# One transformer layer on 8 cores: from equal shares with one program to unequal shares with four programs

## The edit

Each core of a sequence gets its own share and its own program. They own 11, 9, 7 and 5 tiles and have 0, 11, 20 and 27 prefix tiles, all of them real (the prefix input with its zeros is gone, and the whole sequence is the input). The number of expert blocks is 2 per own tile and 7, so 29, 25, 21 and 17. Of the six 2 MB weight pieces of an expert, the first 3, 4, 5 and 5 are converted ahead (42, 56, 70 and 70 converts) and gathered as bfloat16; the others are gathered from float32 in quarters. In three of the programs the attention's output stays in SBUF; the fourth stores and reloads it, as all did before. At the start each engine branches once on the core's number.

```diff
+OWN = (11, 9, 7, 5)
+PRE = (0, 11, 20, 27)
+NCONVP = (3, 4, 5, 5)
...
-NB = 23
-NW = 5
-NW2 = 4
-NCONV = (NE - 1) * NW * 2
+NBM = 2 * NTM + 7
+NW = 6
...
+    def role_program(r):
+        N, NPT = OWN[r], PRE[r]
+        NTT = NPT + N
+        ND = max(NPT, 1)
+        NB = 2 * N + 7
+        NCVP = NCONVP[r]
+        NCONV = (NE - 1) * NCVP * 2
+        G = {11: (4, 4, 3), 9: (3, 3, 3), 7: (4, 3), 5: (3, 2)}[N]
...
+        CONVERTS = ((4, 4, 4, 4, 4, 4, 4, 4), (6, 6, 7, 7, 7, 7, 7, 4), (8, 8, 9, 9, 9, 9, 9, 4), (0, 11, 11, 10, 10, 10, 10, 8))[r]
...
+        def wcount(b, c):
+            return 32 + (16 if c < NCVP else 64) * b
...
+            for p in range(1, NPAIR):
+                load_wq(p)
+                convert(CONVERTS[p - 1])
+                if p + 1 < NPAIR:
+                    load_wkv(p + 1)
...
+            for tt in range(N):
+                add_bout(tt)
+                if r < 3:
+                    convert((2, 2, 1)[r])
...
+            def gather_f(b, c, q):
+                i = (b * NF + c - NCVP) * 4 + q
+                po.indirect_dma_start(piece(c)[:, q * C:(q + 1) * C], None, d_w4,
+                                      bass.IndirectOffsetOnAxis(ap=s_widx4[:, i:i + 1], axis=0),
+                                      bounds_check=last_row4, oob_is_err=False).then_inc(d_w5[q] if c == 5 else d_w[c], 16)
+
+            def gather_w(b, c):
+                if c < NCVP:
+                    i = b * NCVP + c
+                    po.indirect_dma_start(piece(c), None, d_wb[0:(NE - 1) * NCVP * P, :],
+                                          bass.IndirectOffsetOnAxis(ap=s_widx[:, i:i + 1], axis=0),
+                                          bounds_check=last_row[r], oob_is_err=False).then_inc(d_w[c], 16)
+                else:
+                    for q in range(4):
+                        gather_f(b, c, q)
...
+    roles = [role_program(r) for r in range(4)]
...
+    for e, engine in enumerate((nc.sync, nc.gpsimd, nc.scalar, nc.vector, nc.tensor)):
+        number = engine.partition_id()
+        with engine.If(number % 4 < 2):
+            with engine.If(number % 4 < 1):
+                roles[0][e](engine)
+            with engine.Else():
+                roles[1][e](engine)
+        with engine.Else():
+            with engine.If(number % 4 < 3):
+                roles[2][e](engine)
+            with engine.Else():
+                roles[3][e](engine)
```

More of the change, by code:

```diff
@@ L15 @@
 P = 128
-NT = 8
-NPT = 24
-NTT = NPT + NT
+OWN = (11, 9, 7, 5)
+PRE = (0, 11, 20, 27)
+NCONVP = (3, 4, 5, 5)
+NDT = 27
+NTM = 11
+KX = NTM * P
 H = 16
@@ L201, in xr @@
[L201 to L221, removed]
@@ L257, in build_program @@
     g_xb = sem("g_xb")
[L260 to L280, removed]
@@ new lines, in units, with slots_after, qbank @@
+                if 4 <= t < 4 + NQ:
+                    seq.append(("q", t - 4))
+            return seq
+        def slots_after(p, unit):
+            kind, i = unit
+            if kind == "kv":
+                if i >= NPT:
+                    return [(p, i - NPT)]
+                return [(p - 1, N + i)] if p >= 1 and i < 4 else []
+            return [(p - 1, N + i)] if r == 0 and p >= 1 and i < 4 else []
+        def qbank(p, i):
+            return 2 if i % 2 and (r == 0 or p == 0) else 7
@@ new lines, in kvstep, with su, kvsl, kpsl @@
+        def kvstep(p, t):
+            return NTT * p + t
+        def su(p, t):
+            return (NTT - 1) * p + t
+        def kvsl(s, a, b):
+            base = (s % NKV) * 512
+            return s_kv[:, base + a:base + b]
+        def kpsl(m, hh):
+            base = (m % NKP) * 256 + hh * P
+            return s_kp[:, base:base + P]
+        def in_slot(j, lag):
+            c = j - lag
+            return c if 0 <= c < N else None
+        OPBANK = ((0, 1), (3, 7))
+        def sync_program(sp):
+            def load_x(n):
+                if xprev(n) is not None:
+                    sp.wait_ge(a_ln, xprev(n) + 1)
+                sp.dma_start(out=xtile(n)[:, :], in_=d_x[n * P:(n + 1) * P, :]).then_inc(d_xl[xbuf(n)], 16)
+            load_x(0)
+            sp.dma_start(out=s_sq[:], in_=d_sq).then_inc(d_id, 16)
+            for dst, src in ((s_pts[:], d_pts), (s_bq[:], d_bq),
+                             (s_slo[:], d_slopes.partition_broadcast(P)), (s_wgf[:], d_wg)):
+                sp.dma_start(out=dst, in_=src).then_inc(d_const, 16)
+            sp.dma_start(out=s_bkv[:], in_=d_bkv[0:1, :].partition_broadcast(P)).then_inc(d_bkvl, 16)
+            for n in range(1, NTT):
+                load_x(n)
+            sp.dma_start(out=d_meta, in_=d_minit[r]).then_inc(d_init, 16)
+            for p in range(1, NPAIR):
+                sp.wait_ge(v_kv, NTT * p)
+                sp.dma_start(out=s_bkv[:], in_=d_bkv[p:p + 1, :].partition_broadcast(P)).then_inc(d_bkvl, 16)
+                if r == 3:
+                    sp.wait_ge(a_o, N * p)
+                    sp.dma_start(out=d_aT[p - 1], in_=s_aTs[:]).then_inc(d_aTo, 16)
+            sp.wait_ge(p_q, NQ * NPAIR)
+            sp.dma_start(out=s_bout[:], in_=d_bout.partition_broadcast(P)).then_inc(d_boutl, 16)
+            if r == 3:
+                sp.wait_ge(d_aTo, 16 * (NPAIR - 1))
+                sp.wait_ge(p_kv, kvstep(NPAIR - 1, 20) + 1)
+                for p in range(NPAIR - 1):
+                    dst = s_aTa[:].rearrange("p (c h t) -> p c h t", c=N, h=H)[:, :, 2 * p:2 * p + 2, :]
+                    src = d_aT[p].rearrange("p (c h t) -> p c h t", c=N, h=2)
+                    sp.dma_start(out=dst, in_=src).then_inc(d_aTl, 16)
+            def load_xr(tt):
+                sp.dma_start(out=xr(tt)[:, :], in_=d_x[(NPT + tt) * P:(NPT + tt + 1) * P, :]).then_inc(d_xrl[tt % 3], 16)
+            sp.wait_ge(p_kv, NTT * NPAIR)
+            load_xr(0)
+            load_xr(2)
+            sp.wait_ge(v_kv, NTT * NPAIR)
+            sp.dma_start(out=s_rt[:], in_=d_rt).then_inc(d_rtl, 16)
+            sp.wait_ge(v_scm, N * NPAIR)
+            sp.dma_start(out=s_tri2[:], in_=d_tri).then_inc(d_rtl, 16)
+            sp.wait_ge(p_o, N * NPAIR)
+            load_xr(1)
+            for tt in range(N):
+                if 1 <= tt <= N - 3:
+                    sp.wait_ge(d_x1o[(tt - 1) % 3], 16 * ((tt - 1) // 3 + 1))
+                    load_xr(tt + 2)
+                rows = slice(tt * P, (tt + 1) * P)
+                sp.wait_ge(v_res, 2 * (tt + 1))
+                sp.dma_start(out=d_y[rows, :], in_=xr(tt)[:, :]).then_inc(d_x1o[tt % 3], 16)
+                sp.wait_ge(a_ln, NTT + tt + 1)
+                sp.dma_start(out=d_xn[rows, :], in_=xn(tt)[:, :]).then_inc(d_xno[tt % 2], 16)
@@ new lines, in pool_program, with load_wkv, load_wq, convert @@
+        def pool_program(po):
+            def load_wkv(p):
+                if p == 1 and r >= 2:
+                    po.wait_ge(a_ln, NTT)
+                elif p >= 2:
+                    po.wait_ge(p_kv, NTT * (p - 1))
+                for q in range(4):
+                    dst = s_wkv[:, (p % 2) * 8192 + q * 2048:(p % 2) * 8192 + (q + 1) * 2048]
+                    po.dma_start(out=dst, in_=d_wkv[p, :, q * 2048:(q + 1) * 2048]).then_inc(d_wkvl[p % 2][q], 16)
+            def load_wq(p):
+                if p == 0:
+                    po.wait_ge(v_set, 2)
+                    if r > 0:
+                        po.wait_ge(a_ln, 8)
+                else:
+                    po.wait_ge(p_q, NQ * p)
+                po.dma_start(out=s_wq[:], in_=d_wq[p]).then_inc(d_wql, 16)
+            done = 0
+            def convert(n):
+                nonlocal done
+                for i in range(done, min(done + n, NCONV)):
+                    if i >= 2:
+                        po.wait_ge(d_cv[i % 2], 16 * (i // 2))
+                    e, c, cs = 1 + i // 2 // NCVP, i // 2 % NCVP, slice(i % 2 * 2 * C, (i % 2 + 1) * 2 * C)
+                    dst, src = ((e - 1) * NCVP + c) * P, (e * NW + c) * P
+                    po.dma_start(out=d_wb[dst:dst + P, cs], in_=d_wffn[src:src + P, cs]).then_inc(d_cv[i % 2], 16)
+                done = min(done + n, NCONV)
+            def load_first(c):
+                if c == 5:
+                    for q in range(4):
+                        cs = slice(q * C, (q + 1) * C)
+                        po.dma_start(out=piece(5)[:, cs], in_=d_wffn[5 * P:6 * P, cs]).then_inc(d_w5[q], 16)
+                    return
@@ L437, in add_bout @@
-        def add_bout(tt):
-            po.wait_ge(d_xrl[tt % 3], 16 * (tt // 3 + 1))
-            po.tensor_tensor(xr(tt)[:, :], xr(tt)[:, :], s_bout[:], ALU.add).then_inc(g_xb, 1)
-        for c in range(3):
-            load_first(c)
-        po.wait_ge(d_boutl, 16)
-        po.wait_ge(d_init, 32)
-        po.wait_ge(d_initp, 16)
-        for tt in range(NT):
-            add_bout(tt)
-            if tt >= 3:
-                scatter_meta(tt - 3)
-        scatter_meta(NT - 3)
-        scatter_meta(NT - 2)
@@ new lines, in pool_program @@
+            load_wkv(0)
+            load_wq(0)
```

(227 more changed lines are left out.)

1811 lines of the change are left out of this document (793 added, 1018 removed).

## The computation

```
h  = x + LinearAttention(LayerNorm(x))     # 16 heads of 128, Wqkv [2048, 6144], Wout [2048, 2048]
y  = h + MoE(LayerNorm(h))                 # 8 experts, top 2, inner width 1024

LinearAttention, for each head with its slope s:
  o_i = sum over j <= i of exp(-s (i - j)) (q_i . k_j) v_j     # scanned in blocks, with a carried state S

MoE: top-2 logits of x @ w_gate, softmax over the two
  out = sum over the two experts of weight * (silu(x @ wi_0[e]) * (x @ wi_1[e])) @ wo[e]
```

## The kernel as it stood

| | |
|---|---|
| Device time, median of 3 | 1996.62 us (1988.96 to 2004.7) |
| Span of the profiled execution, slowest core (2) | 1990.9 us |
| Spans of the 8 cores | 1954.6, 1965.0, 1990.9, 1964.4, 1954.8, 1990.2, 1973.2, 1978.8 us |
| PE / DVE / ACT / POOL busy | 88% / 29% / 24% / 22% |
| `convert` DMAs | 70 of 1024 KB, median 18.8 us from issue to landing |
| `s_wi` gathers, landing | 7.1 us median |

### One profiled run, no edit

One profiled execution on the slowest core, in us unless ns is written; L12 is line 12 of the kernel. 1 busy time (PEld: TensorE's weight loads), 2 busy tenths in 40 slices (PEclk: granted clock), 3 DMA queues, 4 the chain that ended last, 5 costly groups with the idle time before them and its releaser, 6 DMA issues.

```text
span 1990.9 us, 27266 instructions; the slowest of 8 cores (1954.6 to 1990.9 us)
## 1 busy us (share of the span) xinstructions
PE 1756.9 (88%) x9509; PEld 858.8 (43%) x9672; DVE 574.7 (29%) x1250; ACT 484.0 (24%) x976; POOL 443.2 (22%) x459
## 2 busy tenths in 40 slices
PE   2899799999999999999999977864799888788897
PEld 1455344544445445444454433432344343344443
DVE  3787322323213223132132233462011111011111
ACT  4776321222212222222122212331011111011111
POOL 0000100000000000000001012324355554455454
PEclk9899899999999999999999988986899989899999
DMA  7664789798896996969929999846878898899620
GB/s 179 202 216 175 126 110 111 130 112 117 126 111 103 117 127 96 111 87 134 111 63 144 170 168 188 185 127 117 245 168 251 225 248 197 258 245 263 159 45 1
DMA packets 72466, 301.96 MB, mean 152 GB/s; under 512 B 31574, under 2 KB 32086, under 8 KB 48224
## 3 DMA queue, kind: packets, MB, share of 16 engines
q0 software_dynamic: 59888, 233.56, 67.3%
q1 hardware_dynamic: 12448, 66.65, 11.0%
HBM read 625.58 MB, written 139.67 MB: 384 GB/s over the span
## 4 chain that ended last, share of the span: by engine, by line
PE 64%; DMA 26%; issue 3%; DVE 3%; ACT 3%; POOL 1%; SPq 0%; DVEq 0%; POOLq 0%; ACTq 0%
PE pb L1029 35%; PE pb L1236 12%; DMA s_wi<-wbd,s_widx 11%; PE pb L1115 6%; PE pb L1253 5%; DMA wbd<-wffn_im 4%; DMA y<-s_xr 3%; DMA s_wo<-wout 2%; DMA s_xi<-xp 2%; DVE s_stat L719 1%; PE pb L1131 1%; ACT s_xh L562 1%; DMA s_mt<-metad,s_midx 1%; PE pb L1006 1%; PE pb L1040 1%
## 5 line engine op out<-in xcount | busy, mean ns | idle before, releaser
L1029 PE MATMUL pb<-s_wkv,s_xT 128*128 128x512 bf16 x3995 | 908.7, 381 | 5.7 <-issue 0.4
L1029 PEld LDWEIGHTS pb<-s_wkv,s_xT 128*128 128x128 bf16 x4096 | 392.7, 98 | 431.4 <-issue 9.0
L1236 PE MATMUL pb<-s_wi,s_xgT 128*128 128x512 bf16 x1447 | 342.5, 396 | 75.8 <-DMA s_wi<-wbd,s_widx 72.9
L752 DVE TENSOR_TENSOR s_kv<-pb,s_bkv 128x512 bf16<-128x512 f32 x256 | 176.8, 691 | 607.3 <-PE pb L1040 381.8
L1236 PEld LDWEIGHTS pb<-s_wi,s_xgT 128*128 128x128 bf16 x1472 | 147.7, 101 | 267.4 <-issue 110.7
L579 ACT ACTIVATE s_kp<-s_kv,s_rs 128x128 bf16<-128x128 bf16 x248 | 99.6, 402 | 537.3 <-DVE s_kv L752 537.0
L398 POOL DMA_DIRECT2D wbd<-wffn_im x70 | 36.4, 520 | 612.1 <-DMA wbd<-wffn_im 576.8
L1253 PE MATMUL pb<-s_wo,s_inT 128*128 128x512 bf16 x714 | 161.7, 379 | 8.3 <-DVE s_yb L983 4.5
L969 DVE TENSOR_TENSOR s_inter<-s_silu,pb 128x512 bf16<-128x512 bf16 x46 | 29.5, 683 | 416.7 <-ACT s_silu L685 416.7
L1131 PE MATMUL pb<-s_wo,s_aTr 128*128 128x512 bf16 x436 | 108.4, 406 | 17.2 <-DVE s_xr L861 11.0
L1115 PE MATMUL pb<-s_xT,s_wq 128*128 128x512 bf16 x512 | 117.0, 383 | 6.7 <-DMA s_wq<-wq_im 6.7
(11 more groups left out here) (124 smaller groups left out, 1163.7 us busy)
## 6 DMA issues: line engine op xcount, KB each, us to landing
wbd<-wffn_im POOLq DMA_DIRECT2D x70, 1024.0 KB, 18.8
s_xi<-xp SPq DMA_DIRECT2D x24, 1024.0 KB, 5.6
s_wkv<-wkv_im POOLq DMA_DIRECT2D x32, 512.0 KB, 11.7
s_wq<-wq_im POOLq DMA_DIRECT2D x8, 1024.0 KB, 12.4
s_xi<-xs SPq DMA_DIRECT2D x8, 1024.0 KB, 5.8
s_wo<-wout POOLq DMA_DIRECT2D x16, 512.0 KB, 36.2
s_xr<-xs SPq DMA_DIRECT2D x8, 1024.0 KB, 13.3
s_wi<-wffn_im POOLq DMA_DIRECT2D x8, 1024.0 KB, 13.2
```

Source lines behind the costliest of these rows:

```text
L752: ve.tensor_tensor(kvsl(s, 0, 512), pbank(s % 2), s_bkv[:], ALU.add).then_inc(v_kv, 1)
L1029: mm = te.matmul(pbank(s % 2), s_xT[:, t * C + ch * P:t * C + (ch + 1) * P], s_wkv[:, w0:w0 + 512], start=(ch == 0), stop=(ch == NCH - 1))
L1236: mm = te.matmul(pbank(i), lhs, s_wi[:, ch * C + i * 512:ch * C + (i + 1) * 512], start=(ch == 0), stop=(ch == NCH - 1))
```

## Forecast, written ahead of the run

TensorE was taken to bound the attention and most of the expert stage, with the slowest of four programs counting. Savings per core gave spans of about 1660 to 1750 us; 20 us for DMA on the slowest gave 1770, range 1725 to 1850.

## Timing with the edit

The kernel now needs 7.6% less time.

The changed kernel takes 1842.5 and 1843.38 us; three more runs, in which cores of a die were slowed (1884.76, 2003.83 and 2016.45 us), are left out of the comparison, as such runs are of the experiments below. The ratio to the kernel before is 0.924 with an interval of 0.9185 to 0.930: faster by 7.6%. The forecast was 1770 us, a ratio of 0.887, so about two thirds of the forecast gain came (7.6% of 11.3%).

The account below looks back on a forecast made before the run.

Parts of the forecast that it names:

- That the kernel gets faster, and why: Whole kernel: shares now differ and the slowest of four programs counts; faster by over 1% had chance 0.95.
- An expert block at 22.2 us: Expert stage: an undisturbed block takes 22.2 us, so 6 blocks fewer save the fourth core 133 us.
- The projection stage: Fourth core, projection: an own tile costs near 20 us, so 3 fewer save 55 to 60 us.
- The attention of the fourth core: Attention: same 32 tiles but 3 fewer own tiles, saving 8 x 9 = 73 us.
- a slot: Attention: about ten small matmuls near 0.15 us each, priced at 1.5 us per pair.
- the third core: Savings of 181 us in attention, plus 20, plus 44: 245 us in all, ending about 1725 to 1750 us.
- the query units: Attention: a query tile was priced at 117.0 / 64 = 1.8 us per pair.
- The 20 us added for the DMA: Slowest span: 20 us added because DMA, with dearer expert changes, eats into the gain.
- The branch, a few us once: The branch was forecast to cost a few us once.
- The way to be slower, float32 gathers stalling the second core: Expert stage: seven changes each stall about 55 us, giving 2005 us; slower by over 1% had chance 0.03.
- The second core: 885 us attention, 180 projection, 555 expert blocks plus 107 to 150 at expert changes: about 1740 us.
- The first core: 630 us attention, 210 projection, 644 plus 180 in the expert stage: about 1660 us.

## Review

### Why the prediction was right in its direction and 73 us too low

- **That the kernel gets faster, and why: right.** The time was expected to fall because the slowest core does less. It fell from 1996.6 us to 1842.5 and 1843.4 us, a ratio of 0.924. The main cause is the expert blocks: the core that sets the end computes 17 blocks of 128 rows where every core computed 23, and its expert stage went from 611 to 491 us. With 23 blocks put back on the fourth core alone, that stage took 621 us again and the kernel 1961 us, 1.2% below the kernel before on the same chip. On this core the projection stage gave another 84 us, and the attention took 67 us back.
- **An expert block at 22.2 us: right.** Six blocks less were forecast at 133 us. Six empty blocks added back cost 129.5 us, and the stage itself gave 120 us, while its waits for gathered bfloat16 weights grew from 62 to 83 us: the seven changes of expert stay, with fewer blocks between them.
- **The projection stage: gain under-sized.** 55 to 60 us were forecast for three own tiles. The stage went from 210 to 125 us, by 84 us. Part of that goes with the wait for the attention's output ahead of it: with that wait cured the stage took 139 us, so 71 us is the gain of the tiles. The forecast divided 173 us by eight tiles, counted from 1192 us, but on the core that it was read from the first projection matmul had come at 1159 us.
- **The attention of the fourth core: this is the step that failed.** It was to be 73 us shorter; measured to the first projection matmul it was 67 us longer. The work did shrink, by less than forecast. In the kernel before, a tile of keys and values takes 3.57 us from start to start (330.11 to 333.68 us), and 4.01 us (359.75 to 363.76 us) with a slot, the small matmuls that belong to an own tile, behind it. So a slot adds about half a microsecond, not the 1.5 us that came from adding up overlapping small matmuls. By its own prices the forecast should have had 9.9 us per pair and 79 us, where it wrote 9 and 73 (and 21.4 for the third core, where it wrote 22.6). Over the same four pairs, one took 131.4 us before and 124.8 us without its pause, 6.6 us less where 9 were forecast; with both waits below cured, the first projection matmul came 47 us earlier than before (1110.7 for 1158.0 us). The sign was turned by two waits that the forecast didn't hold.
- **Wait one, the bias (63 us).** The change moves the queries of a pair from ahead of its keys and values into the middle, on all cores with a prefix. In the kernel before, four query units of about 4 us hid the load of the pair's bias, which can be issued only after the last tile of the pair before. In the kernel after, VectorE waited 75.1 us for it in 7 pairs and TensorE 46.1 us, and the matmuls after a pause ran slower, at a granted clock of 0.58 over 9 us: 5.53 us for sixteen instead of 3.45. With a second bias buffer alone the pair fell from 134.1 to 124.8 us and the kernel to 1775 to 1785 us. The forecast priced the query units by their count and didn't ask what they hid.
- **Wait two, the reload of the attention's output (57.5 us).** The fourth core reloads it from DRAM in pieces of 512 bytes, at a time when the DMA engines are full (share 1.01). The seven issues held SyncE's queue for 91.9 us. With pieces of 2560 bytes they took 5.0 us and the wait was 12.1 us; with the small pieces and eight conversions moved away, so that the reload met the end of the backlog (a share of 0.94 while it was issued, 0.14 behind it), they took 11.3 us and no wait was left. Neither the size of the pieces nor the full engines do it alone. The kernel before reloads pieces of 4096 bytes at a share of 0.99; each issue takes 0.32 us and the wait is 2.0 us. The Trainium skill, "Perfetto Trace Analysis", section "DMA Instruction — HWDGE (DVE, Sync)", counts the generation of all descriptors into the issuing instruction and has the engines start early when these don't fit the buffer; a queue held until busy engines take descriptors off fits both runs, but no row here shows the buffer itself.
- **The 20 us added for the DMA: right in the expert stage, missing elsewhere.** At the changes of expert the DMA took back 20 us on core 7; the rest went to a load of 256 KB and one of 2.2 MB that stood right ahead of work.
- **The branch, a few us once: a little more, as far as the start shows.** On core 7 SyncE's first load starts at 8.2 us where it started at 1.1, and VectorE's first instruction at 10.8 where it was 1.1.
- **The way to be slower, float32 gathers stalling the second core: not what bounded.** The second core ended at 1793 us against about 1740 forecast, but it lost 80 us to the same bias wait and ended at 1726 us with the second buffer; its expert stage took 671 us, inside the 662 to 705 forecast, with 13.4 us of waits for float32 output weights. The first core ended at 1739 against about 1660: its attention was shorter than forecast (564 us for 630), its projection stage (295 for 210) and its expert stage (881 for 824) were longer, the last with 88 us of waits for float32 weights (54.9 and 32.8).
- **Both waits cured:** with the second bias buffer and the long pieces together the kernel took 1774.6 to 1783.0 us, ratio 0.896, the fourth cores 1747 us and the third cores 1744 us, inside the 1725 to 1750 forecast for these. The kernel's time is within 5 to 13 us of the 1770 us forecast, but in part by luck: the core that ends last is then the first, at 1770 us, which had been forecast at 1660. The bias buffer alone gives a ratio of 0.8965, so the cure of the reload changes the kernel's time by nothing measurable behind it. That the bias is the larger part on the slowest core rests on the 60 us or more that its cure gave there, against 31 us for the reload's.

### What to carry to other kernels

When units of work are reordered or moved to another core, list what each of them hid before, small loads into single buffers above all; a bias row that was free behind 15 us of matmuls cost about 7% of every pair (9 of 134 us) in front of them. Price small matmuls between large ones by the distance between the starts of the large ones, not by adding their busy times. And when the slowest of several programs counts, forecast each program by stages and look at the transfers that only one of them has.

### What the runs showed of the hardware that was not expected

- **Short pieces are issued fast at the end of a backlog and hold the issuing queue in the middle of one.** The same seven transfers of 320 KB in pieces of 512 bytes took 91.9 us to issue at a DMA share of 1.01, and 11.3 us where the share was 0.94 and then 0.14; in pieces of 2560 bytes, 5.0 us at a share of 1.05. The Trainium skill, "DMA: Bandwidth & Descriptors", section "Why small descriptors are slow (HBM only)", ties the cost of small descriptors to a fixed overhead per packet and fixed descriptor data per operation; 11.3 us here shows that this alone is not what made 91.9.
- **A pause costs more than its length.** Seven pauses of 6.6 us each on core 7 lengthened a pair by about 9 us. Over the 9 us behind one of them the granted clock was 0.58, so mostly 1.2 GHz of 2.4, and 1.00 after; over the pairs the mean was 0.97, and 1.00 once the pauses were gone.
- **Two cores with the same program differ by 28 us or more, and the cause is open.** With both waits cured, cores 0 and 4 run the same program, and core 0 ends 28 to 37 us later in all four runs. TensorE of core 0 shows 18.1 us of gaps marked "issue" at the matmuls of the first expert product and 46.7 us put down to VectorE's copy of the transposed product; core 4 shows 0.2 us and none. In the change's own run it is core 4 that has them (24.8 and 47.7 us). With eight conversions of the fourth core moved, core 0 has them (34.5 and 120.0 us) and core 1 has 54.7 us marked "issue", and that run ends with these two, at 1810 and 1836 us. What starves TensorE there was not tried and stays open; it is not part of the measured outcome, as these cores weren't the last in it.
